# Two attentions in one pipelined step: second attention one tile further ahead, y turned before the logits, projections set among the queries

**Profiler page.** The page is one execution under the profiler, slowest core; times in us unless marked ns, Lnnn a source line. Parts: engine busy times, 40 slices in busy tenths (PEclk is TensorE's granted clock), DMA queues, the critical chain, the costliest instruction groups (busy, mean ns, idle before and its releaser), DMA issues. The chain is left out here.

```text
span 651.7 us, 18570 instructions
## 1 busy us (share of the span) xinstructions
PE 557.5 (86%) x7401; PEld 432.8 (66%) x7401; DVE 431.2 (66%) x1104; ACT 391.4 (60%) x656; POOL 312.0 (48%) x312
## 2 busy tenths in 40 slices
PE   2788999999999999999898989998998574299994
PEld 1666666776676677667666766676666353299994
DVE  5572696479558955885687558836973554477873
ACT  3574786468647755775586458746771250378881
POOL 6261652266246615661566147514741711267774
PEclk9899999999999999999999999999999677599998
DMA  9660000000000000000000000030000590223330
GB/s 221 156 210 1 3 2 2 2 2 25 12 1 11 18 10 1 12 18 9 2 10 19 10 1 12 26 143 5 18 19 1 119 232 9 81 83 96 98 102 20
DMA packets 25546, 29.64 MB, mean 45 GB/s; under 512 B 5743, under 2 KB 21108, under 8 KB 25472
## 3 DMA queue, kind: packets, MB, share of 16 engines
q1 hardware_dynamic: 22688, 22.26, 13.0%
q0 software_dynamic: 2784, 6.32, 2.9%
HBM read 16.86 MB, written 12.16 MB: 45 GB/s over the span
## 5 line engine op out<-in xcount | busy, mean ns | idle before, releaser
L500 POOL TENSOR_TENSOR rstd_rows<-var_rows,minus_half 128x8 f32<-128x8 f32 (+1 forms) x16 | 21.5, 1343 | 175.8 <-DVE var_rows L855 117.7
L664 ACT COPY pT<-shared 128x512 f32<-128x512 f32 x128 | 68.2, 584 | 6.0 <-PE shared L1180 5.8
L1130 PE MATMUL score<-oT,wo_s 64*128 64x256 f32 x512 | 59.3, 382 | 3.0 <-ACT oT L670 3.0
L555 POOL TENSOR_TENSOR ffT<-ffT,tanh_g 128x512 f32<-128x512 f32 x32 | 40.9, 1278 | 41.6 <-DVE tanh_g L937 35.1
L887 DVE TENSOR_REDUCE max<-score 128x16 f32<-128x1024 f32 x32 | 39.1, 1223 | 28.2 <-PE score L1130 27.5
L1130 PEld LDWEIGHTS score<-oT,wo_s 64*128 64x128 f32 x512 | 50.1, 187 | 9.8 <-issue 3.4
L929 DVE RECIPROCAL stage<-shared 128x128 f32<-128x128 f32 x32 | 29.7, 928 | 33.6 <-PE shared L1130 33.6
L670 ACT COPY oT<-shared 128x512 f32<-128x512 f32 x64 | 34.4, 589 | 29.0 <-PE shared L1130 28.9
L755 ACT COPY qT<-shared 128x512 f32<-128x512 f32 x64 | 37.6, 587 | 13.2 <-PE shared L1130 7.5
L892 DVE TENSOR_REDUCE max<-score 128x16 f32<-128x1024 f32 x32 | 38.2, 1193 | 10.4 <-PE score L1130 10.3
L637 POOL DMA_INDIRECT out_x<-qT,token_i x39 | 38.9, 997 | 11.3 <-issue 11.3
(11 more groups left out here) (190 smaller groups left out, 1465.8 us busy)
## 6 DMA issues: line engine op xcount, KB each, us to landing
sorted_in<-filling SPq DMA_DIRECT2D x8, 642.5 KB, 11.5
qT<-sorted_in SPq DMA_DIRECT2D x39, 128.5 KB
expert_all<-in_experts SPq DMA_DIRECT2D x2, 2312.0 KB, 9.4
wo_s<-in_wo SPq DMA_DIRECT2D x2, 512.0 KB, 9.2
out_x<-qT,token_i POOLq DMA_INDIRECT x39, 2.4
x_s<-in_x SPq DMA_DIRECT2D x2, 256.0 KB, 4.0
expert_all<-in_ctx SPq DMA_DIRECT2D x2, 256.0 KB, 4.5
stage<-in_wq SPq DMA_DIRECT2D x1, 512.0 KB, 3.7
```

The costliest lines, as they stand in the source:

```text
L555: nc.gpsimd.tensor_tensor(ffT[:, p, :], ffT[:, p, :], tanh_g[:], ALU.mult).then_inc(gated_ready, 1)
L664: free(s, name, nc.scalar.copy(to[:, half * HP // 2:(half + 1) * HP // 2, :], take(s, name)[:].rearrange("p (h t) -> p h t", h=HP // 2)))
L1130: return nc.tensor.matmul(to, lhsT, rhs, start=start, stop=stop)
```

**Starting point.**

- median of three runs: 655.22 us
- profiled execution: 653.62 us, span 651.7 us, mean granted clock 0.959
- TensorE matmul busy: 557.5 us, 86% of the span
- TensorE weight load: 432.8 us, 66% (beside the matmuls)
- VectorE: 431.2 us, 66%
- ScalarE: 391.4 us, 60%
- GpSimd: 312.0 us, 48%

**Computes.**

```python
xn, cn = layer_norm(layernorm(x)), layer_norm(ctx)         # each with gain and bias
q = xn @ Wq                      # 16 heads of 64; keys and values: one head, shared
out = softmax(q k^T / 8) v       # per head, then @ Wo
out += (silu(xn @ Wff1_gate) * (xn @ Wff1_h)) @ Wff2       # inner width 512
x = x + out
r = layernorm(x); hn = layernorm(r, ln1)                   # second block
q, k, v = hn @ wq + bq, hn @ wk + bk, hn @ wv + bv         # 16 heads of 8
r = r + softmax(q k^T / sqrt(8)) v @ wo + bo
hn2 = layernorm(r, ln2)
e = argmax(hn2 @ gate_w + gate_b)                          # one of 8 experts per token
x = x + r + relu(hn2 @ w1[e] + b1[e]) @ w2[e] + b2[e]
```

**Modification.** The program of each engine is put in another order within the step; nothing is added to the computation, and the copy of the second attention's queries (`queries2_in`) goes from ScalarE to VectorE.

* Start of the step: TensorE turns y first, then projects the keys of the first attention, and then does the logits of the group before (`choices`, until now at the end of the step before). The ranks come at query head 3 instead of 5, the turn of `hn` at head 5, the projections `k2` and `q2` at head 6.
* The second attention's scores of tile 0 come ahead of the loop. In tile `p` TensorE turns its probabilities of tile `p`, does its scores of tile `p + 1` and its product with the values of tile `p`.
* In tile 0 the feed-forward products and both value projections stand ahead of `scores1(s, 1)`. Two chunks of the feed-forward's second product (`w_part`) move into the last tile.
* End of the step: the turns `X` and `C` of the next group come four chunks of `w_part` earlier; `split_x` on VectorE comes ahead of the normalisation of the second block's rows, and ScalarE copies y after the copies of X and C.

```diff
-RANKS_AT = 5
+RANKS_AT = 3
+H_AT = 5
+K2_AT = 6
 # GpSimd
                 for p in range(TILES):
                     if s.attn1:
                         gated(s, p)
+                        if p == 0:
+                            normalise(s, 0)
+                    if s.attn1 and s.attn2 and p + 2 < TILES:
+                        pool.wait_ge(score2_full, s.item2(p) + 1)
+                        spread(s, p + 2)
...
 # ScalarE
                 for p in range(TILES):
                     if s.attn1:
+                        tanh(s, p)
+                        if p == 0:
+                            exp1(s, 0)
+                            if s.attn2:
+                                values2_in(s)
                             keys1_in(s, "V", v1)
-                        tanh(s, p)
+                        if s.attn2:
+                            copy_out("2", pT2, s, p)
                         if p + 1 < TILES:
                             exp1(s, p + 1)
...
+                        if p:
+                            out1(s, p - 1)
+                        copy_out("1", pT1, s, p)
+                        if s.attn2 and p + 1 < TILES:
+                            exp2(s, p + 1)
...
+                if s.prepare:
+                    next_context(s.g + 1)
                 if s.attn1:
                     out1(s, TILES - 1)
                 if s.prepare:
-                    next_context(s.g + 1)
                     next_x(s.g + 1)
+                    free(s, "X", affine(xnT, take(s, "X"), LN_G, LN_B))
+                    free(s, "C", affine(cnT, take(s, "C"), CLN_G, CLN_B))
 # VectorE
+                if s.attn2:
+                    queries2_in(s)
                 if s.attn1:
+                    if s.attn2:
+                        scores2_in(s, 0)
                     scores1_in(s, 0)
+                    gate_times(s, 0)
                     sums1(s, 0)
                 for p in range(TILES):
                     if s.attn1:
                         if p + 1 < TILES:
                             scores1_in(s, p + 1)
-                        gate_times(s, p)
-                    if s.attn2:
+                        if p:
+                            gate_times(s, p)
+                        elif s.attn2:
+                            out2(s, 0)
+                        if s.attn2 and p + 1 < TILES:
+                            scores2_in(s, p + 1)
+                        if s.attn2 and p:
+                            out2(s, p)
+                        if p + 1 < TILES:
+                            sums1(s, p + 1)
...
 # TensorE
+                if s.attn2:
+                    pe.wait_ge(y1_read, s.g)
+                    done(s, "Y", turn(claim(s, "Y"), yT[:].rearrange("p (t d) -> p t d", t=TILES)))
                 if s.attn1:
...
                     done(s, "K", mm(claim(s, "K")[:], wk1_s[:].rearrange("p a d -> p (a d)"), cnT[:]))
...
+                if s.route:
+                    choices(s.before)
...
+                    queries1(s, range(0, H_AT))
...
+                    done(s, "H", turn(claim(s, "H"), hn))
+                if s.attn1:
+                    queries1(s, range(H_AT, K2_AT))
+                if s.attn2:
+                    project2(s)
+                if s.attn1:
+                    queries1(s, range(K2_AT, HP))
...
+                if s.attn2:
+                    scores2(s, 0)
                 if s.attn1:
                     wait_read(pe, s, "K")
                     scores1(s, 0)
...
+                    if p and p + 1 < TILES:
+                        scores1(s, p + 1)
+                    for name, at in ((f"fg{p}", FF), (f"fh{p}", 0)):
+                        done(s, name, mm_x(claim(s, name), wff1_hi, wff1_lo, at + p * P))
+                    if p == 0:
+                        if s.attn2:
+                            project_values2(s)
+                        project_values1(s)
+                        scores1(s, 1)
+                    if s.attn2 and p == TILES - 1:
+                        pe.wait_ge(score1_free, s.item1(TILES))
+                        pe.wait_ge(gated_ready, s.item1(2))
+                        w_part(s, range(0, 2))
+                    if s.attn2:
+                        turn_probs("2", s, p)
+                        if p + 1 < TILES:
+                            scores2(s, p + 1)
+                    if p == 1:
+                        wait_read(pe, s, "V")
+                    if p:
+                        values1(s, p - 1)
+                    if s.attn2:
+                        values2(s, p)
+                    turn_probs("1", s, p)
```

More of the change, by code:

```diff
@@ L59, in psum_uses @@
         uses += ["X0"]
-    if attn1:
-        uses += ["K"]
     if attn2:
@@ L64, in psum_uses @@
     if attn1:
-        uses += [f"Q{h}" for h in range(HP)]
+        uses += ["K"]
+        uses += [f"Q{h}" for h in range(H_AT)]
     if attn2:
-        uses += ["H", "k2", "q2"]
-        if not attn1:
-            uses += ["v2"]
+        uses += ["H"]
+    if attn1:
+        uses += [f"Q{h}" for h in range(H_AT, K2_AT)]
+    if attn2:
+        uses += ["k2", "q2"]
+    if attn1:
+        uses += [f"Q{h}" for h in range(K2_AT, HP)]
+    if attn2 and not attn1:
+        uses += ["v2"]
     for p in range(TILES):
         if attn1:
-            if p == 1:
-                uses += ["V"]
             uses += [f"fg{p}", f"fh{p}"]
[L75 to L81, removed]
-            uses += [f"T2a{p}", f"T2b{p}"]
-        if attn2 and p:
+            if p == 0:
+                uses += (["v2"] if attn2 else []) + ["V"]
+        if attn2:
+            uses += [f"T2a{p}", f"T2b{p}"]
+        if attn1 and p:
+            uses += [f"o1a{p - 1}", f"o1b{p - 1}"]
+        if attn1 and attn2:
+            uses += [f"o2{p}"]
+        elif attn2 and p:
             uses += [f"o2{p - 1}"]
@@ L86, in psum_uses @@
             uses += [f"T1a{p}", f"T1b{p}"]
-    if attn1 and attn2:
-        uses += [f"T2a{TILES - 1}", f"T2b{TILES - 1}"]
     if attn1:
         uses += [f"o1a{TILES - 1}", f"o1b{TILES - 1}"]
[L91 to L94, removed]
+    else:
+        uses += [f"o2{TILES - 1}"]
+    uses += ["P" if attn2 else "B"]
     if prepare:
@@ L588, in body @@
                     spread(s, 0)
+                    if s.attn1:
+                        spread(s, 1)
                 if s.attn1 and not s.attn2:
@@ L591, in body @@
                     inverse_root("next", 2 * TILES, next_var_ready, 2, next_rstd_ready)
-                if s.attn1:
-                    normalise(s, 0)
                 for p in range(TILES):
@@ L596, in body @@
                         gated(s, p)
-                    if s.attn2 and p + 1 < TILES:
+                        if p == 0:
[3 more added lines that the diff above has]
+                        spread(s, p + 2)
+                    if s.attn2 and not s.attn1 and p + 1 < TILES:
                         if p:
@@ L723, in keys1_in, with queries1_in @@
                 free(s, name, nc.scalar.copy(to[:], bank))
[L725 to L732, removed]
+            def queries1_in(s, heads):
+                for h in heads:
+                    if s.route and h == RANKS_AT:
+                        route_in(s)
+                    free(s, f"Q{h}", nc.scalar.copy(qT[:, h, :], take(s, f"Q{h}")[:]))
             def values2_in(s):
@@ L748, in body @@
                     keys1_in(s, "K", k1T)
-                if s.route and not s.attn1:
+                    queries1_in(s, range(0, H_AT))
+                else:
                     route_in(s)
[L751 to L755, removed]
                 if s.attn2:
                     free(s, "H", affine(hnT, take(s, "H"), LN1_G, LN1_B))
+                if s.attn1:
+                    queries1_in(s, range(H_AT, K2_AT))
+                if s.attn2:
                     act.wait_ge(attn2_consts, 2)
@@ L760, in body @@
                 if s.attn1:
-                    exp1(s, 0)
-                if s.attn2:
-                    queries2_in(s)
-                if not s.attn1:
+                    queries1_in(s, range(K2_AT, HP))
+                    if s.attn2:
+                        exp2(s, 0)
+                else:
                     values2_in(s)
@@ L767, in body @@
                     if s.attn1:
-                        if p == 1:
+                        tanh(s, p)
[3 more added lines that the diff above has]
+                                values2_in(s)
                             keys1_in(s, "V", v1)
-                        tanh(s, p)
+                        if s.attn2:
+                            copy_out("2", pT2, s, p)
                         if p + 1 < TILES:
                             exp1(s, p + 1)
[L773 to L779, removed]
-                        exp2(s, p)
[L781 to L785, removed]
+                        if p:
[3 more added lines that the diff above has]
+                            exp2(s, p + 1)
+                    else:
+                        exp2(s, p)
+                        if p:
```

(102 more changed lines are left out.)

**Outcome.** Slower: a run takes 1.1% more time than it did.

The changed kernel took 661.52 us (median of 4 runs, 660.11 to 662.07); the kernel before took 655.47 us beside it. The ratio is 1.0106, 95% interval 1.0083 to 1.0129: slower by 1.1%, and outside the range of the prediction.

What follows compares the result with a forecast made beforehand. TensorE was taken to bound the eight attention steps; 1.4 us over seven steps, 1 us in the first and about 1.8 us in the drain gave 655.2 - 4.2 = 651.0 us, range 643.5 to 657.5.

Steps and rivals of the forecast that it cites:

- the waits that go: TensorE's waits for turned rows at the logits and query-key projection, and for VectorE's division, shrink: about 2.6 us a step.
- the logits' wait: In each step the logits product waits 1.3 us for the turned rows; some 0.3 us was expected to stay.
- the wait ahead of the projections: In each step the query-key projection waits 0.9 us for turned rows; some 0.3 us was expected to stay.
- the wait for VectorE's division: 7.9 us over eight steps goes, since the second attention's result is divided before the bank is wanted.
- the uncovered copy: The second attention's product no longer covers the last output tile's copy; about 1.0 us a step returns.
- the price of starting VectorE's scores later: VectorE's first score work starts later and in one lump, leaving TensorE short of work: 1.4 us, put into tile 1.
- TensorE bounds the steps: In sixty microseconds of the middle of the eight attention steps, TensorE is busy 55.3 and VectorE 42.3.
- start and drain: First step may win 1 us as feed-forward products partly fill its 2.77 us score wait; drain wins about 1.8 us.
- The other side: VectorE's lump holds up every tile, each step loses 0.7 us more, 656.6 us or above; slower overall given 0.21.

**Why the prediction was wrong.**

The prediction was 651.0 us, a gain of 4.2; the changed kernel took 661.52 us against 655.47, a loss of 6.

**The main cause.** The change takes the turn of `hn` and the two projections from their place behind the first tile's scores and puts them among the query heads, and the loop of the tiles is ordered anew with it. VectorE's score work then starts later in each step, 13.2 us after the turn of y against 9.75 us with only y first, and TensorE runs out of work beside it: 4.5 us of new waits a step, where the prediction allowed 1.4. Behind the first scores the turn and the projections, 2.5 us of matmuls, were TensorE's work while VectorE ran its two 1.2 us passes over those scores. In the old loop the runs separate this move from the rest: the kernel before, with only y turned first and the end of the step rearranged, took 644.4 us, 11.5 below the kernel before; with the turn and the projections moved among the queries as well, it took 672.8 us, 18.5 above it. That one move is worth 28 to 30 us in the old loop, almost 4 us a step: half is idle time, 14.0 us over the seven steps, from a wait of 2.67 us ahead of the second tile's scores, and half is that TensorE was busy 13.3 us longer with the same matmuls, at a mean clock of 0.97 where it had been 1.00. The new loop puts other work into that hole and wins back about 11 us, so that 17 us are left between the changed kernel and the one with only y first and the end rearranged. Of these, 7.9 us is one wait: with the last tile's second values product put back behind the first one, where it covers the copy of the output tile, the whole change took 653.6 us, level with the kernel before. The other 9 us are idle time too: with that wait put right TensorE still idles 35.6 us over the seven steps, against 23.1 in the kernel with only y first, and it does so in the waits of the new loop's first tiles, below. That these would vanish if the projections went back behind the first scores is not shown: no run has the new loop with that order.

**Right: the waits that go.** The prediction said that the logits' wait, most of the wait ahead of the projections and the wait for VectorE's division would go, about 2.6 us a step. In one full step of each profile they fell by 2.8 us (1.33 to nothing, 0.87 to 0.22, 0.84 to nothing), and over the whole run from 24.5 us to 5.3.

**Right: the uncovered copy.** It said that the copy of the last output tile would be exposed for 1.0 us more a step. The wait went from 0.25 to 1.27 us, and undoing this alone gave 1.07 us a step back. The price was right.

**Wrong: the price of starting VectorE's scores later.** The prediction saw that VectorE's score work would start later and in one lump, and set down for it "two waits of together 1.4 us into tile 1". This is the step that failed: the mechanism was named, its cost was too small, and no sum leads from the passes of 1.2 us to that figure. The two waits measured 1.16 and 1.30 us, 2.46 together. Three more stood in tile 0, ahead of the second attention's first scores (0.74 us, for the keys that GpSimd lays out and not for VectorE), the first attention's next ones (0.27) and the first values product (0.78), and one of 0.29 us in tile 2; they were in no term of the sum. That is 4.5 us a step. The short waits that the kernel before had in its loop, 1.3 us, went in return, so the term is 3.2 us net where 1.4 was said.

VectorE began its score passes 13.2 us after the turn of y, where it had begun at 8.3. Some of that is only that the key projection and the logits now stand behind the turn: with y first and the projections left in place it was 9.75 us. The other 3.5 us belong to the new place of the projections and to the second attention's scores ahead of the loop. In a stretch of 14 us from 4 us behind its first pass on, VectorE was busy 13.0 us and TensorE 10.8. Taking one pass of 1.2 us out of tile 0 brought 1.06 us a step, so this stretch goes at VectorE's pace. It is not new, though: the same pass was worth 0.79 us a step in the kernel before. The argument "TensorE bounds the steps", from 55.3 us busy against 42.3, overlooked that.

So a step lost 1.1 us where 0.2 us was to be won. In one full step of each profile, 4.1 us of waits went (2.8 of those forecast and 1.3 of short ones) and 5.5 came (4.5 and the 1.0 of the output tile). The difference of 1.4 is what TensorE's idle time shows: 4.72 us before, 6.06 after, and 3.28 in the kernel with only y first and the end rearranged. TensorE's busy time in the changed step is 0.24 us less, which leaves the 1.1 us.

**Wrong: start and drain.** The first step was to win 1 us; the wait for scores went, and one of 3.45 us came ahead of the first turned tile. The first turn of y moved from 64.17 to 63.38 us, but the key projection, which stood ahead of it, now stands behind it: the query products start at 64.34 and 64.53 us, so nothing like 1 us was won there. The drain was to win 1.8 us; from the last turn of y to the end it took 148.0 us before (651.7 - 503.74) and 148.7 after, with one more logits product, 0.8 us, now inside that stretch; no gain of that size shows.

**The other side.** The prediction's strongest way to a slower kernel was that VectorE's lump holds up every tile, not only tile 1, at 0.7 us a step more than said. This came nearest: the waits came in tile 0 beside tile 1, hardly in tile 2, and the step lost 1.3 us more than said. Its figure of 656.6 us does not follow from its own terms, as seven times 0.7 us on 651.0 gives 655.9.

**Not the cause.** The copy of q2 moved to VectorE, 1.9 us a step. With the copy back on ScalarE and all else as changed, the kernel took 662.1 us. VectorE waited 2.0 us for that projection and 1.4 us for the first scores behind it anyway.

**Left open.** Which order of the new loop would be best with the projections back behind the first scores was not tried, so how much of the remaining loss is the new loop's own order, and how much the place of the projections, is not settled. GpSimd's and ScalarE's orders changed with the loop too, and apart from the copy of q2 no run puts them back alone. The account by steps rests on one profile of each kernel.

**What to carry to other kernels.**

Before moving work out of a place because it waits there, ask which wait it covers: in a pipeline with a fixed order on each engine, the products behind a score tile are what TensorE does while the softmax of that tile begins, and here 2.5 us of them put elsewhere cost almost 4 us a step (672.8 against 644.4 us). A change of many moves can hold a gain larger than its loss: here the part that only turned y first and rearranged the end was worth 1.6% by itself. Where an engine has nearly a third of its time idle over the whole step (VectorE was busy 44.8 of 63.1 us), look at the stretch between the first scores and the second tile before saying that it has room.

**What the runs showed of the hardware.**

A wait of 2.67 us of TensorE, in the kernel with the old loop and the projections among the queries, was followed by a granted clock of 0.50 (1.2 GHz) in the next 2 us, and the 64 score products took 1.98 us instead of 1.16. In five of its seven steps the clock fell right behind this wait; in the first and the last it was 0.76 and 0.89 in the first 2 us and 0.50 in the next two. The 3.45 us wait of the changed kernel's first step was followed by the same: the granted clock was 0.50 and the turn took 1.97 us instead of 1.09. Behind the waits of 1.2 to 1.3 us inside the steps the clock was 1.00. So seven waits of 2.6 to 2.7 us cost 13.3 us of longer matmuls beside their own length (against the kernel without them), and several short ones did not. But not every wait of this length does: behind one of 2.80 us in the drain of the changed kernel the clock stayed at 1.00 for 7 us. What makes the difference is not shown. The Trainium skill (TensorE: Matmul & The Clock Gate, Part 1: The HAM clock gate) says that the throttled clock is the default and that activity releases it, with 1.2 and 2.4 GHz as the two states; these rows agree on the two states, with 0.50 and 1.00.
